# Block 1's routing, ranks and scatter moved ahead of the expert tiles, plans and pads in parts, mask transposes in tiles 8 and 9

**Trace summary.** How to read it: one execution, slowest core, us unless ns; L and a number is a source line. 1 busy time by engine, 2 the same in 40 slices (tenths; PEclk the granted TensorE clock), 3 DMA queues, 4 the chain that set the end, 5 groups by cost and what they waited for, 6 DMA issues and landing times. The chain is left out here.

```text
span 515.0 us, 9698 instructions
## 1 busy us (share of the span) xinstructions
PE 433.5 (84%) x3310; PEld 319.1 (62%) x3310; DVE 284.6 (55%) x725; ACT 202.9 (39%) x322; POOL 159.4 (31%) x222
## 2 busy tenths in 40 slices
PE   1768868779598799999998999874998988899995
PEld 1545536456497798889987988542474554555542
DVE  5555656574756444763457685285657274345322
ACT  1338685562123254444443433403203314154541
POOL 1502387875336700000263030646601203030200
PEclk9999998898769799999999999986599999999999
DMA  4809710111315322222353110511000000000112
GB/s 135 218 1 305 226 43 2 43 41 42 103 53 169 129 73 63 67 82 72 98 159 102 45 51 32 150 52 41 1 1 2 1 1 1 0 1 1 41 42 82
DMA packets 35722, 35.64 MB, mean 69 GB/s; under 512 B 8896, under 2 KB 33424, under 8 KB 35677
## 3 DMA queue, kind: packets, MB, share of 16 engines
q1 hardware_dynamic: 32604, 26.64, 17.0%
q0 software_dynamic: 3072, 8.39, 5.2%
HBM read 22.43 MB, written 12.58 MB: 68 GB/s over the span
## 5 line engine op out<-in xcount | busy, mean ns | idle before, releaser
L921 PE MATMUL bank<-big,xt 128*128 x468 | 71.3, 305 | 10.5 <-DVE xt L1687 6.3
L921 PEld LDWEIGHTS bank<-big,xt 128*128 128x128 f32 x468 | 63.8, 202 | 16.8 <-issue 16.5
L948 PE MATMUL bank<-big,ht 128*128 x468 | 66.9, 294 | 1.0 <-DVE ht L1700 1.0
L948 PEld LDWEIGHTS bank<-big,ht 128*128 128x128 f32 x468 | 59.9, 195 | 1.2 <-issue 1.2
L1694 DVE TENSOR_TENSOR ur<-bank,ur 128x512 f32<-128x512 f32 x39 | 26.9, 689 | 59.3 <-ACT ur L1174 59.2
L1307 POOL TENSOR_TENSOR veps<-mv,eps_sb 128x4 f32<-128x4 f32 x16 | 3.2, 200 | 161.1 <-DVE mv L1475 143.6
L1174 ACT ACTIVATE ur<-bank 128x512 f32<-128x512 f32 x39 | 23.3, 597 | 67.7 <-PE bank L921 67.7
L529 PE MATMUL bank<-cst,xn 128*128 128x128 f32 x128 | 24.9, 330 | 24.6 <-DVE xn L1489 15.6
L1352 POOL DMA_INDIRECT z_ring<-rows_out,back_u x16 | 15.4, 965 | 79.4 <-DMA rows_out<-yo 74.9
L1345 POOL DMA_INDIRECT rows_in<-xn,place_u x32 | 31.1, 973 | 26.2 <-DVE place_u L1585 17.5
L529 PEld LDWEIGHTS bank<-cst,xn 128*128 128x128 f32 x128 | 17.8, 168 | 31.4 <-issue 23.4
(11 more groups left out here) (275 smaller groups left out, 873.6 us busy)
## 6 DMA issues: line engine op xcount, KB each, us to landing
unit_raw<-in_w SPq DMA_DIRECT2D x24, 256.0 KB, 6.5
xg<-rows_in SPq DMA_DIRECT2D x39, 128.0 KB, 2.1
rows_out<-yo SPq DMA_DIRECT2D x39, 128.0 KB, 1.7
xs<-in_x SPq DMA_DIRECT2D x4, 512.0 KB, 3.8
out<-xs SPq DMA_DIRECT2D x8, 256.0 KB, 2.1
rows_in<-zeros SPq DMA_DIRECT2D x9, 128.0 KB, 3.1
mask_sb<-in_mask SPq DMA_DIRECT2D x1, 616.0 KB
rows_in<-xn,place_u POOLq DMA_INDIRECT x32, 2.4
```

What stands on the lines that cost most here:

```text
L921: ins = pe.matmul(bank[:, HID[j % 2], n * UW:(n + 1) * UW], x_part[:, k, :], w, start=(k == term == n == 0), stop=(k == KE - 1 and term == 2),
L948: ins = pe.matmul(bank[:, YT, 0:E], h_part[:, cs], w, start=(c == term == 0), stop=(c == 2 * UC - 1 and term == 2), skip_group_check=True)
```

**Starting point.**

| what | value |
|---|---|
| median of three runs | 513.61 us |
| profiled execution's own time / its span | 516.83 us / 515.0 us |
| TensorE matmul, busy share of the span | 84% |
| VectorE, ScalarE, GpSimd | 55%, 39%, 31% |
| TensorE's share of the chain that ended last | 27% (VectorE 2%, issue 1%) |
| first matmul of the first tile's product | 140.43 us |
| transposes of the second attention's mask (16) | 1.06 us |

**Task.**

```python
x = x + tanh(g_xattn[0]) * L0_xattn(layernorm(x), ctx, ctx, mask, W_out, scale, log_C)   # x: (2, 1024, 256)
x = x + tanh(g_ffn[0])   * L0_ffn(layernorm(x), router_w, w1, w2)
x = x + tanh(g_xattn[1]) * L1_xattn(ctx, layernorm(x), mask2, W_kv, b_kv, W_q, b_q, W_o, b_o)
x = x + tanh(g_ffn[1])   * L1_ffn(layernorm(x), U1, V1, b1, U2, V2, b2)

def L0_ffn(x, router_w, w1, w2):          # experts: 4 of width 256, 4 of width 512
    probs = sigmoid(x @ router_w.T)
    topw, sel = top_k(probs, 2)
    combine = one_hot_sum(sel, topw / (topw.sum(-1) + 1e-20))
    h = square(relu(einsum('td,edw->tew', x, W1e)))
    return einsum('ted,te->td', einsum('tew,ewd->ted', h, W2e), combine)
```

**Change tried.**

- Block 1: `route(1)` goes ahead of `project(0, 2)`, `choose` ahead of the moments of block 2, `rank(1)` ahead of the last `weigh`, `place_tokens(1)` behind the inversion; `rank` of blocks 1 and 2 writes banks of the score quad; `scatter(1)` goes ahead of a weight split.
- Blocks 2 and 3: `rank(2)` goes between the first row transposes; two first products go ahead of the turning of block 3, `route(3)` behind `turn_hidden(0)`; VectorE's work is reordered likewise.
- `plan_first` and `plan_third` each become two parts, with other work in between.
- The mask's transposes and copies move from the end of the first attention into tiles 8 and 9.
- The pads are written by threes behind the stores of tiles 1 to 3, instead of all eight behind the load at tile 2.

The diff without its context lines, and without some of the changed waits:

```diff
 def small_bank(kind, i):
-    if i < BL - 2:
+    if i < BL - 2 - kind:
         return SMALL[kind]
-    return (DEN, 0) if kind else (LAST_KEYS if i == BL - 2 else TURN, 0)
+    if kind:
+        return (QUAD[0], QUAD[2], DEN)[i - 1], 0
+    return (LAST_KEYS if i == BL - 2 else TURN), 0
...
             for j in range(TILES):
                 load_rows(j + 4)
-                if j == 2:
-                    sp.wait_ge(padded, 1)
-                    for e in range(NX):
-                        row = sp.value_load(pad_row[0:1, e:e + 1], min_val=0, max_val=DUMP - P)
-                        sp.dma_start(xd[bass.ds(row, P), :], zeros[:]).then_inc(pads_done, 16)
                 sp.wait_ge(taken, j + 1)
                 sp.dma_start(yd[j * P:(j + 1) * P, :], yo[:, j % 3, :]).then_inc(rows_stored[j % 3], 16)
+                if j == 1:
+                    sp.wait_ge(padded, 1)
+                for e in range(NX)[3 * (j - 1):3 * j] if j else ():
+                    row = sp.value_load(pad_row[0:1, e:e + 1], min_val=0, max_val=DUMP - P)
+                    sp.dma_start(xd[bass.ds(row, P), :], zeros[:]).then_inc(pads_done, 16)
...
             def attend0():
-                for i in range(BL):
+                for i in range(BL - 1):
...
+                score_half(G * BL - 1)
+                spread(0, BL - 2, 1)
+                route(1)
+                project(0, BL - 2)
+                weigh(0, BL - 1, 0)
+                rank(1)
+                spread(0, BL - 1, 0)
+                weigh(0, BL - 1, 1)
+                for k in range(KE):
+                    turn(1, BL - 2, k)
                 spread(0, BL - 1, 1)
                 route(BL - 2)
                 project(0, BL - 1)
-                prepare_mask(0)
-                prepare_mask(1)
...
             turn_rows(0)
-            for k in range(KE):
-                turn(1, BL - 1, k)
+            rank(BL - 2)
             turn_rows(1)
             pe.wait_ge(unit_low, 4 * UNITS)
             pe.wait_ge(tabled, 1)
             first_product(0)
+            first_product(1)
+            for k in range(KE):
+                turn(1, BL - 1, k)
+            turn_rows(2)
+            turn_hidden(0)
             route(BL - 1)
-            rank(BL - 2)
-            turn_rows(2)
-            first_product(1)
-            turn_hidden(0)
...
                 if j == 0:
                     rank(BL - 1)
+                elif j in (FIRST - 1, FIRST):
+                    prepare_mask(j - FIRST + 1)
...
-            split_unit(next(units))
             scatter(1)
+            split_unit(next(units))
...
-            invert(0, BL - 1, 1)
-            normalise(0, BL - 1, 1)
-            plan_first()
-            add(0, BL - 1)
-            norm_moments(1, BL - 1)
-            mask_copied(0)
-            mask_copied(1)
-            choose_first(BL - 2)
-            normalise_rows(1, BL - 1)
-            rows_low_part(0)
-            choose_second(BL - 2)
-            rows_low_part(1)
-            square(0)
-            place_tokens(BL - 2)
-            rows_low_part(2)
-            choose_first(BL - 1)
-            choose_second(BL - 1)
-            square(1)
-            hidden_low(0)
+            invert(0, BL - 2, 1)
+            normalise(0, BL - 2, 1)
+            add(0, BL - 2)
+            choose_first(1)
+            choose_second(1)
+            norm_moments(1, BL - 2)
+            invert(0, BL - 1, 0)
+            place_tokens(1)
+            normalise(0, BL - 1, 0)
+            normalise_rows(1, BL - 2)
+            plan_first()
+            invert(0, BL - 1, 1)
+            plan_first_table()
+            normalise(0, BL - 1, 1)
+            choose_first(BL - 2)
+            add(0, BL - 1, range(0, NT // 2))
+            choose_second(BL - 2)
+            add(0, BL - 1, range(NT // 2, NT))
+            rows_low_part(0)
+            norm_moments(1, BL - 1)
+            rows_low_part(1)
+            place_tokens(BL - 2)
+            square(0)
+            normalise_rows(1, BL - 1)
+            square(1)
+            rows_low_part(2)
+            hidden_low(0)
+            choose_first(BL - 1)
             for j in range(TILES):
                 square(j + 2)
-                if j == 1:
+                if j == 0:
+                    choose_second(BL - 1)
+                elif j == 1:
                     place_tokens(BL - 1)
...
                 elif j == 2:
                     plan_third()
+                elif j == 3:
+                    plan_last_table()
+                elif j in (FIRST - 1, FIRST):
+                    mask_copied(j - FIRST + 1)
```

More of the change, by code:

```diff
@@ L85 @@
 FIRST_MAX = (DEN, TURN)
+LAST_TURNS = ((1, BL - 2), (1, BL - 1))
 MINUS = P + RL
@@ L94, in turned_bank @@
 def turned_bank(s, i, k):
-    return QUAD[3] if (s, i, k) == (0, 0, 1) else LAST_KEYS if (s, i, k) == (1, BL - 1, 1) else TURN
+    return QUAD[3] if (s, i, k) == (0, 0, 1) else LAST_KEYS if k and (s, i) in LAST_TURNS else TURN
 def max_bank(i):
@@ L508, in turn @@
                     pe.wait_ge(odds, BL - 1)
+                elif (s, i, k) == (1, BL - 2, 1):
+                    pe.wait_ge(capped, 2 * G * BL)
                 elif k:
@@ L519, in turn @@
                     pe.wait_ge(rowmax, G * PAIRS)
-                if (s, i) == (1, BL - 1):
-                    pe.wait_ge(kv_copied, 5 + k)
+                if (s, i, k) == (2, 0, 0):
+                    pe.wait_ge(kv_copied, 6)
                 if k == 0 and s == 2 and i:
@@ L608, in weigh @@
                     pe.wait_ge(max_ready, 1)
-                if a == 0 and g and i >= 2:
-                    pe.wait_ge(placed, i - 1)
+                if a == 0 and g and i == 2:
+                    pe.wait_ge(placed, 1)
                 for c in range(PAIRS):
@@ L670, in prepare_mask @@
                 pe.wait_ge(ready, 5)
-                pe.wait_ge(odds, BL - 1)
-                pe.wait_ge(turned_high, KE * (order[1, BL - 2] + 1))
+                pe.wait_ge(odds, BL)
+                pe.wait_ge(turned_high, KE * (order[1, BL - 1] + 1))
                 for t in range(NB * NT):
@@ L858, in route @@
                 pe.wait_ge(turned_high, KE * (order[1, i] + 1))
-                if i < BL - 2:
-                    if i + 3 < BL:
-                        pe.wait_ge(turned_low, low_count(0, i + 3, 1))
+                if i == 0:
+                    pe.wait_ge(turned_low, low_count(0, 3, 1))
                 elif i == BL - 2:
@@ L875, in rank @@
                 pe.wait_ge(chosen, i + 1)
-                if i < BL - 2:
+                if i == 0:
                     pe.wait_ge(normed[0], G * (i + 2) + 1)
-                elif i == BL - 2:
+                elif i < BL - 1:
+                    pe.wait_ge(capped, 2 * G * BL)
+                else:
                     pe.wait_ge(added[0], NT * BL)
-                else:
-                    pe.wait_ge(placed, i)
                 o = small(1, i, (NT + 1) * NX).rearrange("p (t e) -> p t e", e=NX)
@@ L932, in turn_hidden @@
                     pe.wait_ge(low, j)
+                else:
+                    pe.wait_ge(placed, BL - 1)
                 for c in range(2 * UC):
@@ L1220, in _ @@
                     route_odds(i - 2)
-                else:
+                elif i < BL - 1:
                     turned_high_copy(1, i - 1, 0)
             unit_high_part(LAST_UNIT)
-            turned_high_copy(1, BL - 2, 1)
             copy_weighed(0, BL - 1, 1)
+            for k in range(KE):
+                turned_high_copy(1, BL - 2, k)
             route_odds(BL - 2)
             rows_high_part(0)
+            rows_high_part(1)
+            rectify(0)
+            rectify(1)
             for k in range(KE):
                 turned_high_copy(1, BL - 1, k)
-            rows_high_part(1)
-            rectify(0)
+            rows_high_part(2)
+            hidden_high(0)
             route_odds(BL - 1)
-            rows_high_part(2)
-            rectify(1)
-            hidden_high(0)
             for j in range(TILES):
@@ L1382, in _ @@
                     split_unit(next(units))
+            scatter(1)
             split_unit(next(units))
-            scatter(1)
             rsqrt(1, BL - 1)
@@ L1519, in normalise, with add @@
                 v.tensor_tensor(at[:, g, :], at[:, g, :], bank[:, DEN, :], ALU.mult).then_inc(normed[a], 1)
-            def add(a, i):
+            def add(a, i, tiles=range(NT)):
                 if i < 0:
@@ L1526, in add @@
                     dve.wait_ge(biased, NT * bias_at[2, i])
-                for t in range(NT):
+                for t in tiles:
                     dve.wait_ge(projected[a], NT // 2 * i + t // 2 + 1)
@@ L1619, in plan_first, with plan_first_table @@
                 link(v.tensor_scalar(step[:, 0:NX], whole[:], float(-P), float(REGION), ALU.mult, ALU.add))
+            def plan_first_table():
                 tile_table(tile_first, NX, starts[:, 1:NX + 1], step[:, 0:NX], unit_step, 0.0, tabled)
@@ L1643, in plan_third, with plan_last_table @@
```

(1 more changed line is left out.)

**Predicted.** TensorE was taken to wait at the expert tiles for block 1's scattered rows, then run at a low clock. 5 + 1 + 2.5 - 1 = 7.5 us off 513.6 gave 506.0 us, range 501.5 to 511.0.

**Outcome.** Run time went down by 1.1%.

The changed kernel takes 509.02 us in the median of 18 runs (504.31 to 514.46), beside 513.83 us for 18 runs of the kernel before (511.24 to 517.71). The ratio is 0.9889, with a 95% interval of 0.9868 to 0.9910: 5.7 us faster, between 4.6 and 6.8. It is taken over fast runs alone, without two of the changed kernel's 18 that count as slow (512.61 and 514.46 us), and it isn't the ratio of the two medians, which lie 4.8 us apart. The profiled execution took 508.89 us, its span 507.1 us; that of the kernel before took 516.83 us, 3.0 us more than its kernel's median.

The account below looks back on a forecast made before the run.

Parts of the forecast that it names:

- First loads: Loads of the first tile's rows: scatter ahead of the split 2.8 us, earlier placing about as much; together 5 us won.
- Routing block 1 earlier: Block 1's routing ahead of a projection: earlier placing gives about 2.8 us, less what it delays block 2's projection.
- Half of the wait and of the low clock: Entry to the expert tiles: half of the 5.8 us wait stays; 1 of 4 us lost to low clock is won.
- Last plan and pads: First products' 5.2 us wait for VectorE's xt: plan cut in two and pads in threes remove about half, 2.5 us.
- Mask transposes: 1.06 us of transposes, until now done while TensorE would have waited, move into tiles it fills: 1 us lost.
- its way to a slower kernel at nearly ten microseconds: Block 3's turning and routing late, TensorE idle: another 5.8 us wait and 4 us low clock, near 516 us; slower 0.06.

**Why the prediction was right, and where its sum was off.**

The forecast was 506.0 us with a range of 501.5 to 511.0; 509.02 us were measured, and the ratio of 0.9889 makes it 5.7 us faster where 7.6 were forecast. Main cause of the gain, as forecast: TensorE enters the expert tiles earlier, because the first rows are loaded 4.25 us earlier (130.68 instead of 134.93 us) and block 3's turning no longer stands ahead of the first products. The first product starts 4.4 us earlier, and product 2 (the first product of tile 2), by which both kernels have done the same work, 5.0 us. 1.5 us are given back between products 2 and 5, and 2.4 us are won between products 5 and 8, where eight writes of zero rows no longer stand in one piece ahead of the load of tile 7. At product 8 the sum is 5.9 us. That it comes near the measured 5.7 is in part luck: it is the difference of two executions whose whole spans lie 7.9 us apart, and the one before was 3.0 us longer than its kernel's median. By whole times, the moves that remain with scatter, pads and plan put back hold 3.2 us (plus or minus 1.7), and these three parts 2.5 us (plus or minus 2.0).

- *First loads, 5 us forecast.* 4.25 us in the traces. The reasons were half right. The forecast gave 2.8 us to the weight split alone, but with only the scatter put back behind it the loads and the first product came 1.5 us later, as the split then runs partly while the places are still computed. The remaining part is block 1's places, written at 117.59 instead of 119.50 us. The forecast also took an earlier load to be an earlier product. With the scatter ahead of the split as the only change to the kernel before, the loads went out 2.46 us earlier and the first product started 0.34 us earlier, for TensorE then waited 2.69 us for block 3's normalised rows; the time fell by 1.2 us, with an interval that holds zero. In the new order these rows no longer stand ahead of the first product. How much that order is worth in whole time, no run shows by itself: the execution with only the scatter moved had won 3.6 us by product 2, at a higher clock.
- *Routing block 1 earlier.* Its scores were made at 102.30 instead of 106.75 us, but its choice was finished at 113.84 instead of 114.00 us. VectorE had the sums of block 2 to do first, and they came later: the projection they need started at 104.00 instead of 103.19 us, behind the routing. The choice then began 1.06 us earlier (108.53 instead of 109.59 us) but took 5.3 instead of 4.4 us, as more of it fell into a stretch in which GpSimd split weights. What moved the places up was that the ranks were counted right behind the choice, in a bank of their own (113.89 instead of 117.87 us), and not the routing.
- *Half of the wait and of the low clock, 1 us forecast.* The wait for the first rows fell from 5.8 to 2.1 us. That half of it would stay did not fit the forecast's own 5 us of earlier loads: TensorE's attention work, mask transposes included, ended 0.5 us sooner, and rows that come 4.2 us earlier then shorten the wait by 3.7 us. From the first rows to product 2 the same work took 12.50 instead of 13.31 us, 0.8 us won.
- *Last plan and pads (the zero rows), 2.5 us forecast.* 2.4 us in the traces between products 5 and 8 (17.11 to 14.75 us), but not in the way forecast, which was to halve VectorE's wait. TensorE's idle time there fell only from 3.3 to 2.7 us; the other 1.8 us go with the clock, 0.66 from 170 to 180 us before and 1.00 after. It fell behind a wait of 2.47 us for xt, the turned rows that VectorE writes; after the change no wait there was longer than 1.10 us. How much of this is the execution's luck is open: with the scatter ahead as the only change to the kernel before, pads and plan still in one piece, TensorE waited 2.15 us at the same place, yet the clock stayed at 1.00 and the stretch took 15.8 us. With the pads alone back in one piece, TensorE waited 4.43 us for one load and was 2.9 us behind at product 8; with the plan in one piece as well it was 3.1 us. So the plan's wait of 2.5 us in the kernel before stood in the shadow of the pads; the plan in one piece without them was not run. In whole times the two together are worth 3.6 us, plus or minus 2.3, and the pads alone 1.8, plus or minus 2.2.
- *Mask transposes, 1 us of loss forecast.* Less: the two tiles with 1.22 us of transposes take 4.12 and 4.05 us from one first product to the next, where the other three between products 8 and 13 take 3.81 to 3.84, so about 0.5 us. The sums from product 8 to 13 hide it (19.84 before, 19.66 us after), as before had one tile of 4.45 us with 0.48 us of idle time and no releaser.
- *Not in the sum: block 3's choice.* It now falls between products 2 and 5, and the ranks on TensorE wait for it: 0.63 us, then 1.36 us of idle time, then a first product at 2.73 instead of 1.7 us. Products 2 to 5 take 16.19 us where before took 14.71. The gap comes again in every variant that keeps the ranks there (1.33 to 1.38 us), the long product does not: with the scatter put back it took 1.71 us at a clock of 1.00, and products 2 to 5 took 15.43 us. So about 0.7 us of the 1.5 go with the place of the ranks, and the rest with the low clock of that execution (0.83 from 150 to 160 us). The forecast had seen block 3 come late, as its way to a slower kernel at nearly ten microseconds, but by its turning and routing: these waited for nothing, and the ranks did. With the ranks moved behind the next first product the stretch from product 2 to 8 took 27.6 instead of 30.9 us in its trace, the fastest of six executions; its median, 506.83 us, has a ratio of 0.9880 that can't be told from 0.9889.

So the sum of the terms was too high by 1.6 us in the traces: 1.0 us too much for loads and clock together (6 forecast, 5.0 at product 2) and 1.5 us of missing ranks, against 1 us of mask transposes that did not show at product 8.

What stays open: with scatter, pads and plan all back, 2.5 us were lost (plus or minus 2.0) and 3.2 us of gain stayed. The trace puts the rest at the start of the tiles, where the first product is still 2.3 us earlier than in the kernel before (it is 2.2 of the 4.4 us behind). It isn't divided further between the earlier places and the order of the products; no run took one of them alone. Nor do the whole times decide between scatter and pads: each alone loses less than its interval.

**What to carry to other kernels.**

Before a wait is priced, look for what stands next in the order of the waiting engine: loads that went out 2.5 us earlier moved the first product by 0.3 us where another result was due at the same time, and loads 4.25 us earlier moved it by 4.4 us where that result had been placed behind it. A queue's engine works in order too, so a burst of small transfers (eight of 128 KB at about 1.1 us each) holds up the next load behind it (here the eight took 8.3 to 9.1 us), and may hide behind another wait that is named first. Work that goes into a full engine need not cost its busy time: 1.22 us of transposes cost about 0.5 us here. A short wait can cost more than its length: 0.63 us of waiting had 1.36 us of idle time behind it. And before the parts of a gain are read from one pair of traces, look at how far the two executions lie from their medians.

**What the runs showed of the hardware.**

- Operations with two operands on VectorE took longer while GpSimd split weights. In the changed kernel the same elementwise operation on 128x32 elements with two operands (line 1564) took 0.75 us at 109.74 us, inside GpSimd's 5.54 us of splitting from 106.90 us, and 0.19 us at 146.53 us, when GpSimd only issued indirect transfers; the reduction of line 1563 took 0.19 us both times:

```profile
106.90 5.54 POOL L1353 TENSOR_TENSOR big<-unit_raw,big 128x256 fp32r<-128x256 f32 x8
...
109.52 0.19 DVE L1563 TENSOR_REDUCE gw<-route 128x4 f32<-128x32 f32 x1
...
109.74 0.75 DVE L1564 TENSOR_TENSOR route<-route,gw 128x32 f32<-128x32 f32 x1
...
146.53 0.19 DVE L1564 TENSOR_TENSOR route<-route,gw 128x32 f32<-128x32 f32 x1
```

  The Trainium skill, page "SBUF — State Buffer", section "Who interferes with whom", says that a VectorE instruction with two inputs in that memory contends with a GpSimd instruction that reads it, and that a reduction on trn2 does not. The trace agrees: 0.75 beside 0.19 us for the operation with two inputs, 0.19 us both times for the reduction.
- A first product that follows at once on a wait of TensorE starts late, with no releaser in the profile: 1.36 us behind ranks that had waited (151.32 us) and 1.36 us behind row transposes that had waited (136.02 us). In the variants with the ranks in the same place the two gaps were 1.33 to 1.38 and 1.08 to 1.36 us; where the engine had not waited just before, the gap in the changed kernel is 0 to 0.74 us. The program has two loads of registers at that place, which read the product's weight addresses. That they are the gap is argued from the order of the program and not shown: with the ranks moved, product 3 waits 1.04 us for VectorE's xt instead, which may cover them. The Trainium skill, page "DMA: Bandwidth & Descriptors", section "Latency and other measured facts", gives a floor of about 600 ns for a `tensor_load`. If the two loads are such instructions, which no row here shows, they would be 1.2 us by an estimate from that page, and the gap is 1.36 us.
- The same start led to different clocks. With the scatter ahead of the split alone, product 0 began 0.34 us earlier than before, yet the granted clock from 140 to 150 us was 0.93 and not 0.50, and product 2 began 3.6 us earlier. TensorE had waited 3.36 and 2.69 us there, instead of 5.8 us in one piece. The profiled execution was the fastest of ten of that kernel (507.76 us, the median 512.63), so this is one execution's clock and not that kernel's gain.
